# Routed down products of the first expert layer in three 16-bit products instead of one 32-bit product

**Profile.** The page is one execution under the profiler, slowest core; times in us unless marked ns, Lnnn a source line. Parts: engine busy times, 40 slices in busy tenths (PEclk is TensorE's granted clock), DMA queues, the critical chain, the costliest instruction groups (busy, mean ns, idle before and its releaser), DMA issues. The chain is left out here.

```text
span 792.5 us, 20229 instructions
## 1 busy us (share of the span) xinstructions
PE 670.1 (85%) x8001; PEld 563.1 (71%) x8001; DVE 475.1 (60%) x1062; ACT 338.3 (43%) x678; POOL 152.6 (19%) x159
## 2 busy tenths in 40 slices
PE   2997799877997999999998758999998616999992
PEld 1597788763676999999765546988987514676772
DVE  2588688747335555555233475877875474877760
ACT  1254656533223445454221124544553313776761
POOL 3220000000730000000172000000000006186754
PEclk9899999858999999999998868999998655999997
DMA  7761022250417788887420000000000136476713
GB/s 167 204 195 61 7 88 93 93 154 3 119 45 212 213 229 229 229 241 219 121 64 26 1 1 2 10 6 11 11 6 9 51 91 156 119 192 149 176 28 70
DMA packets 38367, 81.26 MB, mean 103 GB/s; under 512 B 7767, under 2 KB 19279, under 8 KB 38278
## 3 DMA queue, kind: packets, MB, share of 16 engines
q1 hardware_dynamic: 29046, 65.19, 29.6%
q0 software_dynamic: 9248, 15.03, 7.3%
HBM read 65.75 MB, written 15.32 MB: 102 GB/s over the span
## 5 line engine op out<-in xcount | busy, mean ns | idle before, releaser
L1694 DVE SCALAR_TENSOR_TENSOR shared<-wraw,shared 128x768 f16<-128x768 f32 x75 | 71.4, 954 | 13.1 <-ACT shared L1253 12.1
L1253 ACT ACTIVATE shared<-wraw 128x768 f16<-128x768 f32 x75 | 62.6, 838 | 15.2 <-DMA wraw<-e_wa 14.8
L1085 PE MATMUL ps<-wd,hb 128*96 128x192 f32 x384 | 66.2, 330 | 0.7 <-ACT ysb L1431 0.7
L1085 PEld LDWEIGHTS ps<-wd,hb 128*96 128x96 f32 x384 | 61.1, 163 | 3.4 <-issue 3.4
L1396 ACT ACTIVATE silu<-ps 128x432 f32<-128x432 f32 (+1 forms) x36 | 17.9, 500 | 88.9 <-PE ps L414 76.8
L610 POOL DMA_INDIRECT big<-slots,slot_i x22 | 21.8, 989 | 172.9 <-SPq L550 166.5
L624 POOL COPY tok_in<-tok_of 108x3 uint32<-108x3 uint32 (+1 forms) x9 | 7.4, 821 | 229.9 <-DVE tok_of L2008 229.9
L648 POOL DMA_INDIRECT slots<-work,tok_out x24 | 44.0, 1833 | 36.6 <-issue 23.6
L1027 PE MATMUL ps<-wd,big 128*108 128x192 f32 x264 | 44.1, 327 | 2.6 <-DVE big L2040 2.6
L2102 DVE SCALAR_TENSOR_TENSOR hb<-ps,silu 128x384 f32<-128x384 f32 x48 | 26.6, 553 | 32.7 <-ACT silu L1425 32.7
L1027 PEld LDWEIGHTS ps<-wd,big 128*108 128x108 f32 x264 | 42.9, 174 | 3.7 <-DVE big L2040 3.3
(11 more groups left out here) (303 smaller groups left out, 2197.8 us busy)
## 6 DMA issues: line engine op xcount, KB each, us to landing
wraw<-e_wa SPq DMA_DIRECT2D x48, 288.0 KB, 3.4
wd<-e_wd SPq DMA_DIRECT2D x24, 576.0 KB, 6.0
wraw<-e_wa SPq DMA_DIRECT2D x48, 192.0 KB, 3.7
slots<-zero POOLq DMA_DIRECT2D x11, 576.0 KB, 3.9
wraw<-e_wa SPq DMA_DIRECT2D x48, 96.0 KB, 3.4
big<-w SPq DMA_DIRECT2D x4, 907.5 KB
shared<-xcol SPq DMA_DIRECT2D x7, 408.4 KB
xg<-slots SPq DMA_DIRECT2D x16, 144.0 KB, 5.6
```

The costliest lines, as they stand in the source:

```text
L1085: mm = nc.tensor.matmul(ps[:BT[l], 7, j * D:(j + 1) * D], hb[:, s, o:o + BT[l]], wd[:, s, q, :], start=q == 0, stop=q == HC - 1)
L1253: nc.scalar.mul(wah[s][:, p, :], wraw[:, p, :], W_SCALE).then_inc(B[l]["wh"], 1)
L1694: nc.vector.scalar_tensor_tensor(out=wal[s][:, p, :], in0=wraw[:, p, :], scalar=W_SCALE, in1=wah[s][:, p, :], op0=ALU.mult, op1=ALU.subtra ...
```

**Starting point.**

| What | Value |
|---|---|
| median of 3 runs | 794.64 us |
| the profiled execution, its own time | 794.36 us |
| its span in the profile | 792.5 us |
| mean granted TensorE clock | 0.908 |
| TensorE busy / VectorE / ScalarE / GpSimd, share of the span | 85% / 60% / 43% / 19% |
| the same in the stretch from 299 to 309 us, inside the loop | 10.00 / 5.49 / 4.35 / 0.00 of 10 us |
| granted clock and DMA engines' busy share there | 1.00, 0.81 (222 GB/s) |

**Computes.**

```python
def _L0_ffn_ref(hidden_states, gate_w, shared_wg, shared_wu, shared_wd, wg, wu, wd):
    H, I, E, S, K = (192, 768, 16, 2, 2)
    ...
    topk_w, topk_idx = jax.lax.top_k(routing_weights, K)
    ...
    ge = jnp.einsum('nh,ehi->eni', x, wg)
    ue = jnp.einsum('nh,ehi->eni', x, wu)
    ye = jnp.einsum('eni,eih->enh', jax.nn.silu(ge) * ue, wd)
    routed_out = jnp.einsum('ne,enh->nh', combine, ye)
    return (shared_out + routed_out).reshape(B, T, H)
```

**Modification.** The hidden tile and the down weights of the first layer's routed blocks are each split into a high and a low 16-bit part (`hb0h`, `hb0l`, `wd0h`, `wd0l`), and the down product becomes three 16-bit products: high by high, high by low, low by high, 36 matmuls of 192 columns in a block. ScalarE copies the high part of each third of the hidden tile and VectorE subtracts it for the low part. GpSimd scales the weights in place, copies the high part and subtracts it, three instructions over 128 x 1152 elements in a block. The results are scaled back when ScalarE takes them out of PSUM. The reload of `wd` now waits for GpSimd's last instruction on it instead of the down product. Besides, some semaphores of the first phase are merged, and the load of the token bias moves ahead of the weight loads.

```diff
@@ -264,6 +264,12 @@
     o_wd1 = 4 * BL + 2 * HC * BL
     wd1h, wd1l = (big[:, o_wd1 + i * HC * D:o_wd1 + (i + 1) * HC * D].bitcast(F16).rearrange(
         "p (s q n) -> p s q n", s=2, q=HC) for i in range(2))
+    o_h0 = HC * 4 * G
+    hb0h, hb0l = (big[:, o_h0 + i * HC * BLOCK[0]:o_h0 + (i + 1) * HC * BLOCK[0]].bitcast(F16).rearrange(
+        "p (s n) -> p s n", s=2) for i in range(2))
+    o_wd0 = o_h0 + 2 * HC * BLOCK[0]
+    wd0h, wd0l = (big[:, o_wd0 + i * HC * D:o_wd0 + (i + 1) * HC * D].bitcast(F16).rearrange(
+        "p (s q n) -> p s q n", s=2, q=HC) for i in range(2))
     quot, rest = sb("quot", [G, 2, NT]), sb("rest", [G, 2, NT])
     whl = sb("whl", [G, 2, 2, NT], F16)
     o_hot = 2 * NT * G // 2
...
@@ -324,8 +330,8 @@
                                                   ("scat", "comb", "ydone", "gup", "silu", "mul", "dnp", "dne"))}
          for l in range(2)]
 
-    b_names = ("tp", "teh", "te", "wh", "wl", "gu", "sl", "hm", "dn", "ye")
-    B = [{n: sem(f"b{l}_{n}") for n in b_names + (("hh", "hl", "dh", "dl") if l else ())} for l in range(2)]
+    b_names = ("tp", "teh", "te", "wh", "wl", "gu", "sl", "hm", "dn", "ye", "hh", "hl", "dh", "dl")
+    B = [{n: sem(f"b{l}_{n}") for n in b_names} for l in range(2)]
     w_in = [sems(f"b{l}_w", PIECES) for l in range(2)]
     xg_in, wd_in, y_out = ([sems(f"b{l}_{n}", 2) for l in range(2)] for n in ("xg", "wd", "yo"))
     FLYING = 4
...
@@ -502,7 +508,7 @@
                     e = sp.value_load(ebi[0:1, bass.ds(n, 1)], min_val=0, max_val=EXPERTS[l] - 1)
                     if isinstance(n, int) and n == 0 and l == 0:
                         sp.wait_ge(m["dnp"], NT)
-                    wait_from(sp, b["dl" if l else "dn"], n - 1)
+                    wait_from(sp, b["dl"], n - 1)
                     sp.dma_start(wd[:, s, :, :].rearrange("p m n -> p (m n)"), e_wd[l][bass.ds(e * 128, 128), :]
                                  ).then_inc(wd_in[l][s], 16)
 
...
@@ -601,6 +607,22 @@
                     nc.gpsimd.indirect_dma_start(
                         out=slots_dram, out_offset=bass.IndirectOffsetOnAxis(ap=slot_i[:rows, k, t:t + 1], axis=0),
                         in_=xn[:rows, t, :], in_offset=None).then_inc(m["scat"], 16)
+            pairs = blocks_of(pool, 0)
+
+            def split_down(n, s, k, more):
+
+                pool.wait_ge(wd_in[0][s], 16 * (k + 1))
+                wait_from(pool, B[0]["dn"], n - 1)
+                pool.sem_inc(B[0]["dh"], 1)
+                nc.gpsimd.tensor_scalar(wd[:, s, :, :], wd[:, s, :, :], W_SCALE, None, ALU.mult
+                                        ).then_inc(B[0]["dh"], 1)
+                pool.wait_ge(B[0]["dh"], 4 * n + 2)
+                pool.sem_inc(B[0]["dh"], 1)
+                nc.gpsimd.tensor_copy(wd0h[:, s, :, :], wd[:, s, :, :]).then_inc(B[0]["dh"], 1)
+                pool.wait_ge(B[0]["dh"], 4 * n + 4)
+                nc.gpsimd.tensor_tensor(wd0l[:, s, :, :], wd[:, s, :, :], wd0h[:, s, :, :], ALU.subtract
+                                        ).then_inc(B[0]["dl"], 1)
+            over_blocks(pairs, split_down)(pool)
             pool.wait_ge(m["ydone"], 1)
             for t in range(NT):
                 for k in range(2):
...
@@ -1076,14 +1098,15 @@
                         mm.then_inc(b["gu"], 1)
 
                 def down_y(n, s, k):
-                    pe.wait_ge(wd_in[l][s], 16 * (k + 1))
-                    pe.wait_ge(b["hm"], 3 * (n + 1))
+                    pe.wait_ge(b["dl"], n + 1)
+                    pe.wait_ge(b["hl"], 3 * (n + 1))
                     wait_from(pe, b["ye"], n)
                     for j in range(2):
                         for q in range(HC):
                             o = q * BLOCK[l] + j * BT[l]
-                            mm = nc.tensor.matmul(ps[:BT[l], 7, j * D:(j + 1) * D], hb[:, s, o:o + BT[l]],
-                                                  wd[:, s, q, :], start=q == 0, stop=q == HC - 1)
+                            mm = product(ps[:BT[l], 7, j * D:(j + 1) * D],
+                                         [x[:, s, o:o + BT[l]] for x in (hb0h, hb0l)],
+                                         [w[:, s, q, :] for w in (wd0h, wd0l)], q == 0, q == HC - 1)
                     mm.then_inc(b["dn"], 1)
 
                 def turn_x1(n, s, k):
...
@@ -1428,8 +1451,16 @@
                 def take_y(n, s, k):
                     act.wait_ge(b["dn"], n + 1)
                     wait_from(act, y_out[l][s], 16 * k)
-                    nc.scalar.copy(ysb[:BT[l], s, :, :].rearrange("p j n -> p (j n)"), ps[:BT[l], 7, 0:2 * D]
-                                   ).then_inc(b["ye"], 1)
+                    nc.scalar.mul(ysb[:BT[l], s, :, :].rearrange("p j n -> p (j n)"), ps[:BT[l], 7, 0:2 * D],
+                                  1 / W_SCALE).then_inc(b["ye"], 1)
+
+                def hidden(n, s, third):
+
+                    act.wait_ge(b["hm"], 3 * n + third + 1)
+                    if third == 0:
+                        wait_from(act, b["dn"], n - 1)
+                    part = slice(2 * third * BLOCK[0], 2 * (third + 1) * BLOCK[0])
+                    nc.scalar.copy(hb0h[:, s, part], hb[:, s, part]).then_inc(b["hh"], 1)
 
                 def free1(n):
 
@@ -1474,9 +1505,12 @@
                 def step(n, s, k, more):
                     if more:
                         take_x(n + 1, 1 - s)
+                    if not isinstance(n, int) or n >= 1:
+                        hidden(n - 1, 1 - s, 2)
                     for i in range(PIECES):
-                        if more or l == 0:
-                            split_piece(l, n + 1, 1 - s, i, lambda: free(n + 1))
+                        split_piece(l, n + 1, 1 - s, i, lambda: free(n + 1))
+                        if i:
+                            hidden(n, s, i - 1)
                         swish(n, s, i)
                     if not isinstance(n, int) or n >= 1:
                         take_y(n - 1, 1 - s, k - 1 + s)
...
@@ -2098,7 +2132,6 @@
                 def multiply(n, s, third):
                     pair = (s + third) % 2
                     dve.wait_ge(b["sl"], 3 * n + third + 1)
-                    wait_from(dve, b["dn"], n - 1)
                     nc.vector.scalar_tensor_tensor(
                         out=hb[:, s, 2 * third * BLOCK[l]:2 * (third + 1) * BLOCK[l]],
                         in0=ps[:, 2 * third + 1, 0:2 * BLOCK[l]], scalar=XW, in1=silu[:, pair, 0:2 * BLOCK[l]],
@@ -2129,12 +2162,23 @@
                                                    in1=wd1h[:, s, :, :], op0=ALU.mult, op1=ALU.subtract
                                                    ).then_inc(b["dl"], 1)
 
+                def hidden(n, s, third):
+
+                    dve.wait_ge(b["hh"], 3 * n + third + 1)
+                    part = slice(2 * third * BLOCK[0], 2 * (third + 1) * BLOCK[0])
+                    nc.vector.scalar_tensor_tensor(out=hb0l[:, s, part], in0=hb[:, s, part], scalar=1.0,
+                                                   in1=hb0h[:, s, part], op0=ALU.mult, op1=ALU.subtract
+                                                   ).then_inc(b["hl"], 1)
+
                 def step(n, s, k, more):
                     if more:
                         take_x(n + 1, 1 - s)
+                    if not isinstance(n, int) or n >= 1:
+                        hidden(n - 1, 1 - s, 2)
                     for i in range(PIECES):
-                        if more or l == 0:
-                            split_piece(l, n + 1, 1 - s, i)
+                        split_piece(l, n + 1, 1 - s, i)
+                        if i:
+                            hidden(n, s, i - 1)
                         multiply(n, s, i)
 
                 def step1(n, s, k, more):
...
```

More of the change, by code:

```diff
@@ L296, in program @@
     yg = big[:G, HC * 4 * G:HC * 4 * G + 2 * NT * D].rearrange("p (k t n) -> p k t n", k=2, t=NT)
-    s_const, s_taps, s_tokb = sem("s_const"), sem("s_taps"), sem("s_tokb")
+    s_const, s_taps = sem("s_const"), sem("s_taps")
     s_w5 = sems("s_w5", 4)
@@ L302, in program @@
     s_att1_hi, s_att1_lo = sem("s_att1_hi"), sem("s_att1_lo")
-    s_attw, s_gatew, s_wo, s_wd = sems("s_attw", 2), sem("s_gatew"), sem("s_wo"), sem("s_wd")
-    s_shared_in = sems("s_shared_in", PIECES)
+    s_attw, s_gatew, s_wd = sems("s_attw", 2), sem("s_gatew"), sem("s_wd")
+    s_shared_in = sem("s_shared_in")
     s_att_split, s_gate_split, s_high = sem("s_att_split"), sem("s_gate_split"), sem("s_high")
@@ L465, in _ @@
             sp.dma_start(b5_sb[:, :, :], beta5).then_inc(s_taps, 16)
+            sp.dma_start(tokb_sb[:, :], tok_b).then_inc(s_taps, 16)
             sp.dma_start(w5_sb[:, 0:2, :, :], w5[:, 0:2, :, :]).then_inc(s_w5[0], 16)
@@ L470, in _ @@
                 sp.dma_start(w5_sb[:, c:c + 2, :, :], w5[:, c:c + 2, :, :]).then_inc(s_w5[c // 2], 16)
-            sp.dma_start(tokb_sb[:, :], tok_b).then_inc(s_tokb, 16)
             for t in range(NT):
@@ L480, in _ @@
             for p in range(PIECES):
```

(20 more changed lines are left out.)

**Estimate beforehand.** TensorE was taken to bound the routed loop before; with GpSimd and VectorE taking turns, 4.5 + 5.3 = 9.8 us a step, 0.8 us over today's, adds 12 us over 16 blocks: 806 us. Predicted 805 us, range 779 to 821 us.

**Effect.** Change in run time: +8.4%.

The kernel takes 865.91 us (median of 4 runs, 855.69 to 868.78) against 795.87 us for the kernel before on the same occasions: a ratio of 1.0842, 95% interval 1.0741 to 1.0943. The ratio leaves out the execution of 868.78 us, which counts as slow (over 1.5% above the fastest), and compares means: 862.5 with 795.6 us. The profiled execution took 865.09 us, its span is 863.2 us, 70.7 us more than before.

The account below looks back on a forecast made before the run.

Parts of the forecast that it names:

- TensorE bounds the loop: Loop over the routed blocks: TensorE busy without a gap; the change cuts the step from 9.03 to 8.07 us, 15 us overall.
- engines that run side by side: Strongest case for the other side: the engines overlap, TensorE keeps the bound, kernel at 779 us; faster by over 0.5%: 0.35.
- VectorE and ScalarE have room for the added splits: Each step of the routed loop: VectorE's work makes 6.7 us, ScalarE stays under 6.5 us, so both fit.
- GpSimd and VectorE take turns: Routed loop: GpSimd waits for VectorE when both read SBUF, 12 us more over 16 blocks; slower by over 0.5%: 0.55.
- GpSimd needs about 5.3 us a block: GpSimd's three passes over 1152 columns: about 5.3 us, between 3.2 us and 7.4 us.
- the upper bound of 7.4 us: GpSimd's three passes in a block, at one memset time of 1.06 us per tile read or written: 7.4 us.
- The step is the sum of VectorE's instructions with two SBUF inputs and GpSimd's time: Step of the routed loop: 4.5 us for three weight and three hidden splits plus 5.3 us of GpSimd, 9.8 us.

**Why the kernel became slower, and where the prediction failed.**

The kernel took 865.9 us, where 805 us were forecast with a range of 779 to 821 us. The main cause: GpSimd's three instructions on the down weights (scaling, cast, subtraction) and VectorE's splits, which form the low 16-bit parts of the hidden tile and of the gate and up weights and read two SBUF tiles each, ran one behind the other instead of side by side. VectorE's hidden split of 0.55 us took up to 3.25 us and its weight split of 0.96 us up to 3.68 us, and TensorE, which waits for the next block's split weights before its gate and up products, stood idle for 3.9 us of a step on average. The average step of the loop, one block, grew from 8.97 to 13.48 us; that is 63 of the 70.7 us by which the profiled execution became longer. With GpSimd's instructions left out from the third block on, and all the added VectorE and ScalarE work kept, the kernel took 797.2 us instead of 865.9 us. With 8.3 us a block of GpSimd memsets in their place, which only write, VectorE's instructions kept their 0.55 and 0.96 us and the kernel took 814.8 us.

The Trainium skill, "SBUF — State Buffer", section "Who interferes with whom", states this: a VectorE instruction with two SBUF inputs contends with a GpSimd instruction that reads SBUF, not with one that only writes it. The trace agrees with both halves, by a hidden split stretched to 3.24 us beside the scaling and by others that kept their 0.55 us beside the memsets.

Point by point:

- *TensorE bounds the loop, and the change takes 0.96 us a block from it, from 9.03 to 8.07 us.* The size was about right: the step before was 8.97 us, and in the runs with nothing on GpSimd steps of 7.9 to 8.1 us appeared. It wasn't all to be had: with the weights split by ScalarE and VectorE the steps averaged 8.37 us, since TensorE waited 3.6 us in eleven steps for loaded rows, and 5.7 us went to the first and the last block. That version took 792.0 us against 794.0 us, not the 779 us that the prediction gave for engines that run side by side.
- *VectorE and ScalarE have room for the added splits.* Right, as the 797.2 us without GpSimd's instructions from the third block on show: no split of VectorE was stretched there.
- *GpSimd and VectorE take turns, which makes the kernel slower.* The mechanism was right, but all that it had from the trace was that copies of three columns took 1.16 us on GpSimd, which could have had other reasons.
- *GpSimd needs about 5.3 us a block.* This term of the sum was mis-sized: it needed 7.3 us (3.30 for the scaling, 1.27 for the cast, 2.73 for the subtraction), near the upper bound of 7.4 us. The upper bound should have been carried into the range.
- *The step is the sum of VectorE's instructions with two SBUF inputs and GpSimd's time, 4.5 + 5.3 = 9.8 us.* This is the step that failed: it was 13.48 us. Of the missing 3.7 us the mis-sized GpSimd term is 2.0 us, and 1.7 us are missing even with 7.3 us in the sum, 11.8 us. The run without the scaling has the same gap: 4.5 + 4.1 = 8.6 us, and steps of 10.27 us. The sum lets VectorE's other 2.2 us run beside GpSimd, but VectorE works in order: a product with an input in PSUM, ready at 303.98 us, started at 307.26 us, when the blocked split ahead of it ended. The two stretched lines grew by 37.8 + 45.4 = 83 us over 16 blocks (109.4 - 75 x 0.955 and 71.8 - 48 x 0.55), 5.2 us a block. With that VectorE was busy for 11.4 us of a step, and for the other 2.1 us idle, mostly until TensorE and ScalarE had the input of its next product. TensorE's slower clock can lengthen that wait, though one step at a granted clock of 1.00 took 13.6 us as well; how much of the 1.7 us is the order and how much the clock isn't separated.
- *Not in the prediction at all: the clock.* TensorE's granted clock was 1.00 in the middle of the loop before, and again 1.00 in the loop of the run without GpSimd's instructions. After the change the engine was idle for 3.9 us of a step, and the granted clock over the fourteen steps was 0.88, with 9.6 us busy for work that took 8.1 us in a step at 1.00. So of the 5.4 us by which the step exceeds the 8.07 us of the prediction 3.9 us are idle time and 1.5 us slower matmuls.

The dose fits as well: with the scaling left out GpSimd worked 4.1 us a block instead of 7.3 us, the step was 3.2 us shorter (10.27 us) and the kernel took 817.2 us.

The 6.5 us by which the first result came later are in part the same collisions: with the down weights split by ScalarE and VectorE it came 2.05 us later. So are most of the 4.0 us at the end, where TensorE's last down product waited 7.5 us for the last hidden split: without GpSimd's instructions in the last block the end was only 0.5 us longer than before. With the weights split by ScalarE and VectorE it was 3.6 us longer, as no other block hides these splits there. What shortened the part behind the loop by 2.9 us stays open.

**What to carry to other kernels.**

Before work goes to an idle GpSimd, list which of its instructions read SBUF and which of VectorE's have two SBUF inputs at the same time. Where both are many, add GpSimd's time to VectorE's whole queue, not to the colliding instructions alone: here VectorE had 6.7 us of its own a block (three weight splits of 0.95 us and seven instructions of 0.55 us), which gives 6.7 + 7.3 = 14.0 us, and 10.8 us without the scaling, 0.5 us above the measured steps each time. Two cases don't make that a law, but it is the safer bound. And where an operand gets split in a pipeline, count the last block's split at full price, and see whether the loads for the next block still land in time before counting on a shorter step.

**What the runs showed of the hardware.**

- In the kernel after, GpSimd's scaling of 128 x 1152 32-bit elements in place took 3.12 us at least, its cast to 16 bits 1.14 us and its subtraction 2.55 us; a memset of that size took 1.06 us. The scaling, with one tile read, was the slowest, which hadn't been expected. The Trainium skill, "GPSIMD Engine Reference", section "Elementwise — side-by-side cycle accounting", gives about 2.6 cycles an element for a two-input operation; at its clock of 1.2 GHz that is an estimate of 2.5 us, and the trace agrees, with 2.55 us.
- The wait goes both ways: in the run without the scaling a cast of GpSimd that started at 326.41 us, together with a weight split of VectorE (326.42 us, 0.95 us), took 1.96 us instead of 1.14 us, and the scaling up to 3.83 us in the kernel after.
- A stretched instruction shows as busy in the profile. VectorE's busy share rose from 60% to 67% of a longer span, though a good part of that was waiting: the two lines of splits grew by 83 us. The mean of one line against the kernel before (1461 and 954 ns) and its minimum, median and maximum (941, 958 and 3675 ns) tell it.
